# Transformer layer on one core: first slots reordered, low parts of the maps a slot later, last chunk run in two halves of 256 tokens

### What does this kernel compute?

```python
def attn(x):                                   # W_qkv 128 x 3072, W_f 64 x 64, W_out 1024 x 128
    q, k, v = split(x @ W_qkv)                 # 16 heads of 64 each
    q, k = relu(q @ W_f + b_f), relu(k @ W_f + b_f)
    kv = einsum('bhnd,bhne->bhde', k, v)
    out = einsum('bhnd,bhde->bhne', q, kv)
    out = out / (einsum('bhnd,bhd->bhn', q, k.sum(axis=2))[..., None] + 1e-6)
    return merge_heads(out) @ W_out + b_out

def ffn(x):                                    # W_exp 128 x 512, W_con 512 x 128
    h = butterfly(x @ W_exp + b_exp, up_weights)            # 9 stages of 2 x 2 products
    h = gelu(h + up_bias, exact)
    return butterfly(h, down_weights) @ W_con + b_con + down_bias

x = layernorm(x + attn(x))
x = layernorm(x + ffn(x))
```

### Which lines change?

It has four parts. (1) First slots: TensorE folds W_f into the key weights before it transposes x; it waits for the bias row only at the first key product's bias matmul; the folds into the query weights move from behind the first key product to behind the second; and the transposes of W_con and of the two halves of the value weights, which stood together in slot 1, go to slots 0, 1 and 2. (2) The low part of the first two maps of each batch that uses them (`m_lo`) is computed one slot later on VectorE; and the down steps 7 and 8 write a term to an SBUF tile in place of the attention bank, so that the first attention product waits for step 6 in place of step 8. (3) The last reciprocal stands ahead of the first layer norm of its slot. (4) The slots end at 42; chunk 5's last transposes and layer norm move from slot 43 to slot 42, and what remains of chunks 6 and 7 stands behind the slots. There the last chunk's copies, transposes, additions, layer norms, up product, down product and store run as two halves of 256 tokens, which use the desk and the spare bank in turn.

```diff
@@ -62,7 +62,9 @@
     RC = 2
     XBUF = 4
     X1BUF = 4
-    SLOTS = 48
+    SLOTS = 43
+    LAST = BATCH * CHUNKS - 1
...
         XT_SLOT[TILES * (b - 1) + 6] = (b, 1)
     ATTN_LAST = [ATTN_AT + (PAIRS // 2) * (n + 1) - 1 for n in range(ALLCH)]
-    ATT_T_SLOT = {ATTN_LAST[n] + 1: n for n in range(ALLCH)}
-    X1T_SLOT = {ATTN_LAST[n] + 2: n for n in range(ALLCH)}
+    ATT_T_SLOT = {ATTN_LAST[n] + 1: n for n in range(LAST)}
+    X1T_SLOT = {ATTN_LAST[n] + 2: n for n in range(LAST)}
     UPS = {}
     DOWN_SLOT = {}
...
+                               (6, [41, 41, 42, 42], None, None)]:
         for i in range(HT):
             UPS.setdefault(ups[i], []).append(HT * n + i)
-        DOWN_SLOT[down] = n
-        YT_SLOT[back] = n
+        if n < LAST - 1:
+            DOWN_SLOT[down] = n
+            YT_SLOT[back] = n
     WEIGHTS_SLOT = 16
 
 
     DOWN_STEP_SLOT = {1: 0, 2: 1, 3: 2, 5: 3, 6: 4, 7: 5, 8: 6, 9: 7, 10: 8}
     PS_STEP = 3
+    PS_LAST = 7
 
     BIAS_SLOT = {10: [0, 1], 11: [2, 3], 12: [4, 5], 13: [6]}
...
             ring_of[use] = len(ring_of)
-
-
-    desk_of = {("wq",): 0, ("v", 0): 1, ("v", 1): 2, ("wcon",): 3}
+    for use in [("down", LAST - 1), *[("up", HT * LAST + i, g) for g in range(2) for i in range(HT)],
+                ("down", LAST, 0), ("down", LAST, 1)]:
+        ring_of[use] = len(ring_of)
+
+
+    desk_of = {("wq",): 0, ("wcon",): 1, ("v", 0): 2, ("v", 1): 3}
+    WCON_SLOT = 0
+    V_SLOT = {1: 0, 2: 1}
     for s in range(SLOTS):
         order = []
         if s in KSUM_SLOT:
@@ -173,6 +183,10 @@
             order.append(("x1", X1T_SLOT[s]))
         for use in order:
             desk_of[use] = len(desk_of)
+
+    for use in [("attn", LAST, 0), ("x1", LAST, 0), ("y", LAST - 1), ("y", LAST, 0)]:
+        desk_of[use] = len(desk_of)
+    spare_of = {("attn", LAST, 1): 0, ("x1", LAST, 1): 1, ("y", LAST, 1): 2}
 
     xs_view = x.rearrange("b (t p) c -> b p t c", p=128)
...
@@ -442,13 +468,17 @@
             load_down(7)
             spread(0)
             load_down(8)
-            for n in range(1, ALLCH + 4):
+            for n in range(1, LAST + 4):
                 if n < ALLCH:
                     spread(n)
                 if n >= 4:
                     store_out(n - 4)
-            for i in range(2):
-                sp.wait_ge(s_out[i], 16 * (ALLCH // 2))
+            for g in range(2):
+                sp.wait_ge(s_yo, LAST + 1 + g)
+                sp.dma_start(out_view[LAST, :, 2 * g:2 * g + 2, :], y[:, LAST % 2, 2 * g:2 * g + 2, :])\
+                    .then_inc(s_out[LAST % 2], 16)
+            sp.wait_ge(s_out[0], 16 * (ALLCH // 2))
+            sp.wait_ge(s_out[1], 16 * (ALLCH // 2 + 1))
 
         @block.gpsimd
         def _(pool):
@@ -507,6 +537,22 @@
                 if s in YT_SLOT:
                     rstd_of(1, YT_SLOT[s])
 
+            def rstd_half(i, g):
+                tiles = slice(2 * g, 2 * g + 2)
+                pool.wait_ge(s_mv[i], QUADS * LAST + 2 * (g + 1))
+                g_ = nc.gpsimd
+                g_.tensor_tensor(var_eps[i][:, tiles], mean_var[i][:, tiles, 1], ln_eps[:, :].to_broadcast([128, 2]),
+                                 ALU.add).then_inc(s_ve[i], 1)
+                pool.wait_ge(s_ve[i], LAST + 1 + g)
+                g_.tensor_tensor(rstd[i][:, tiles], var_eps[i][:, tiles], minus_half[:, :].to_broadcast([128, 2]),
+                                 ALU.pow).then_inc(s_rs[i], 1)
+
+            rstd_half(0, 0)
+            rstd_half(0, 1)
+            rstd_of(1, LAST - 1)
+            rstd_half(1, 0)
+            rstd_half(1, 1)
+
         @block.tensor
         def _(pe):
...
@@ -565,6 +611,8 @@
                 cols = slice(half * CH, (half + 1) * CH)
                 dst = bank(("k", kt, half))[:, :]
                 split(dst, (xT_h[:, b % 2, tok], xT_l[:, b % 2, tok]), (wk_h[:, cols], wk_l[:, cols]), stop=False)
+                if kt == 0 and half == 0:
+                    pe.wait_ge(s_bfl, 1)
                 t_.matmul(dst, ones_r[:, :], bf_rows[:, :], start=False, stop=True).then_inc(s_made, 1)
 
             def project_q(i):
@@ -630,7 +678,7 @@
                     pe.wait_ge(s_dtaken, desk_of["maps", b, p // (PAIRS // 2)] + 1)
                 if a == 0:
 
-                    pe.wait_ge(s_dn, 3 * STAGES)
+                    pe.wait_ge(s_dn, 3 * PS_LAST)
                 elif p == 0:
                     pe.wait_ge(s_atc, a // PAIRS)
...
@@ -698,28 +746,22 @@
             pe.wait_ge(s_const, 2)
             transpose_weights(2, ring[0]).then_inc(s_wT, 1)
             transpose_weights(3, ring[1]).then_inc(s_wT, 1)
-            pe.wait_ge(s_xs[0], 16)
-            transpose_tiles(kx_ps[0], lambda i: xs[0][:, i, :]).then_inc(s_xp, 1)
             pe.wait_ge(s_wf, 32)
             pe.wait_ge(s_wTa, 1)
             fold_wf(2, attn_ps)
             pe.wait_ge(s_wTd, 1)
             fold_wf(3, spare_ps)
+            pe.wait_ge(s_xs[0], 16)
+            transpose_tiles(kx_ps[0], lambda i: xs[0][:, i, :]).then_inc(s_xp, 1)
             transpose_tiles(kx_ps[1], lambda i: xs[0][:, QUADS + i, :]).then_inc(s_xp, 1)
             transpose_weights(0, desk).then_inc(s_dmade, 1)
             transpose_weights(1, ring[2]).then_inc(s_wT, 1)
             pe.wait_ge(s_wh, 2)
             pe.wait_ge(s_wl, 2)
-            pe.wait_ge(s_bfl, 1)
 
             for s in range(SLOTS):
                 for kt in k_tiles(s)[:1]:
                     project_k(kt, 0)
-                if s == 0:
-                    pe.wait_ge(s_dtaken, desk_of["wq",] + 1)
-                    fold_wf(0, attn_ps)
-                    pe.wait_ge(s_wTa, 2)
-                    fold_wf(1, spare_ps)
                 if s == FIRST:
                     pe.wait_ge(s_wh, 4)
                     pe.wait_ge(s_wl, 4)
@@ -741,6 +783,12 @@
                     transpose_attn(ATT_T_SLOT[s])
                 for kt in k_tiles(s)[:1]:
                     project_k(kt, 1)
+                if s == 0:
+
+                    pe.wait_ge(s_dtaken, desk_of["wq",] + 1)
+                    fold_wf(0, attn_ps)
+                    pe.wait_ge(s_wTa, 2)
+                    fold_wf(1, spare_ps)
                 if s in YT_SLOT:
                     transpose_y(YT_SLOT[s])
                 for a in adds(s)[1:]:
@@ -750,8 +798,15 @@
                 for kt in k_tiles(s)[1:]:
                     project_k(kt, 0)
                     project_k(kt, 1)
+                if s in V_SLOT:
+                    take_desk(("v", V_SLOT[s]))
+                    transpose_weights(4 + V_SLOT[s], desk).then_inc(s_dmade, 1)
                 for kt in kx_tiles(s)[1:]:
                     add_kx(kt)
+                if s == WCON_SLOT:
+                    take_desk(("wcon",))
+                    pe.wait_ge(s_wffn, 32)
+                    transpose_tiles(desk, lambda i: wcon_raw[:, i, :]).then_inc(s_dmade, 1)
                 if s < NO_KEYS:
                     for i in q_steps(s)[1:]:
                         project_q(i)
@@ -765,14 +820,6 @@
                     bias_columns()
                 if s in XT_SLOT:
                     transpose_x(*XT_SLOT[s])
-                if s == 1:
-                    for grp in range(2):
-                        take_desk(("v", grp))
-                        transpose_weights(4 + grp, desk).then_inc(s_dmade, 1)
-                if s == 1:
-                    take_desk(("wcon",))
-                    pe.wait_ge(s_wffn, 32)
-                    transpose_tiles(desk, lambda i: wcon_raw[:, i, :]).then_inc(s_dmade, 1)
                 if s == 3:
                     pe.wait_ge(s_wout, 32)
...
@@ -787,6 +834,54 @@
                 if s in X1T_SLOT:
                     transpose_x1(X1T_SLOT[s])
 
+            def take_half(use):
+                if use[2] == 0:
+                    pe.wait_ge(s_dtaken, desk_of[use])
+                elif spare_of[use]:
+                    pe.wait_ge(s_staken, spare_of[use])
+                else:
+
+                    pe.wait_ge(s_dn, 3 * STAGES)
+
+            def transpose_half(use, src):
+                for i in range(2):
+                    last = t_.transpose(half_bank(use)[:, i * 128:(i + 1) * 128], src(2 * use[2] + i), ident[:, :])
+                last.then_inc(half_made(use)[0], 1)
+
+            for g in range(2):
+                take_half(("attn", LAST, g))
+                pe.wait_ge(s_atc, LAST + 1 + g)
+                transpose_half(("attn", LAST, g), lambda i: attnT[:, i * 128:(i + 1) * 128])
+            down(LAST - 1)
+            for g in range(2):
+                take_half(("x1", LAST, g))
+                pe.wait_ge(s_x1, LAST + 1 + g)
+                transpose_half(("x1", LAST, g), lambda i: x1[:, LAST % X1BUF, i, :])
+            for g in range(2):
+                for i in range(HT):
+                    use = ("up", HT * LAST + i, g)
+                    take_ring(use)
+                    if i == 0:
+                        pe.wait_ge(*half_taken(("x1", LAST, g)))
```

(141 more changed lines are left out.)

### Where does the old version spend its time?

The page is one execution under the profiler, slowest core; times in us unless marked ns, Lnnn a source line. Parts: engine busy times, 40 slices in busy tenths (PEclk is TensorE's granted clock), DMA queues, the critical chain, the costliest instruction groups (busy, mean ns, idle before and its releaser), DMA issues.

```text
span 349.4 us, 5085 instructions
## 1 busy us (share of the span) xinstructions
PE 321.5 (92%) x1825; PEld 222.5 (64%) x1825; DVE 227.2 (65%) x471; ACT 165.5 (47%) x273; POOL 77.6 (22%) x77
## 2 busy tenths in 40 slices
PE   4998999999799999999999999999999799999870
PEld 3855677766477767677777677577777466455440
DVE  2534999984979577756632876458638826575643
ACT  3532345444446464565564646365656543233340
POOL 4079599950000001101000110011001102111211
PEclk9999999999999999999999999999999999999996
DMA  6992353826502800720081005600370092190021
GB/s 178 289 265 62 120 180 122 258 108 159 144 2 65 181 0 5 175 68 3 6 217 23 0 2 130 144 2 3 89 185 2 4 215 58 45 248 12 0 61 31
DMA packets 25602, 33.73 MB, mean 97 GB/s; under 512 B 4169, under 2 KB 14441, under 8 KB 25577
## 3 DMA queue, kind: packets, MB, share of 16 engines
q1 hardware_dynamic: 25416, 33.38, 36.2%
q10 hardware_dynamic: 160, 0.03, 0.0%
HBM read 31.04 MB, written 2.36 MB: 96 GB/s over the span
## 4 chain that ended last, share of the span: by engine, by line
PE 77%; DVE 10%; DMA 4%; SPq 2%; issue 2%; POOL 2%; ACT 1%; POOLq 0%; DVEq 0%; ACTq 0%
PE ring L516 27%; PE kx_ps L588 14%; PE attn_ps L516 8%; PE ring L684 7%; PE ring L608 4%; PE attn_ps L638 4%; PE desk L525 4%; PE ring L568 4%; DMA x<-_L_ffn_down_weights_dram 2%; PE desk L622 2%; PE desk L597 2%; DVE qn L1061 2%; DMA xs<-in_L_attn_x_dram 2%; DVE stats L1070 1%; SPq L419 1%
## 5 line engine op out<-in xcount | busy, mean ns | idle before, releaser
L813 ACT ACTIVATE q<-ring,bf_col 128x512 f32<-128x512 f32 x64 | 43.9, 689 | 51.9 <-PE ring L516 51.4
L588 PE MATMUL kx_ps<-k,xs 128*128 128x512 f32 x128 | 60.2, 592 | 0.8 <-ACT k L806 0.8
L492 POOL TENSOR_TENSOR var_eps<-mean_var,ln_eps 128x4 f32<-128x4 f32 x16 | 7.5, 467 | 235.0 <-DVE mean_var L1074 235.0
L806 ACT ACTIVATE k<-ring 128x512 f32<-128x512 f32 x64 | 38.3, 599 | 32.6 <-PE ring L568 32.4
L1061 DVE TENSOR_TENSOR qn<-q,recips 128x512 f32<-128x512 f32 x64 | 42.2, 698 | 3.3 <-DMA recips<-recip_rows 3.3
L960 DVE TENSOR_TENSOR qn_l<-qn,qn_h 128x512 fp32r<-128x512 f32 x48 | 32.1, 680 | 15.2 <-ACT qn_h L799 15.1
L484 POOL TENSOR_TENSOR y<-hid,y_up 128x512 f32<-128x512 f32 x18 | 34.5, 1941 | 20.0 <-DMA hid<-in_L_ffn_up_weights_dram 19.2
L799 ACT ACTIVATE qn_h<-qn 128x512 fp32r<-128x512 f32 x48 | 29.6, 628 | 17.0 <-DVE qn L1061 17.0
L588 PEld LDWEIGHTS kx_ps<-k,xs 128*128 128x128 f32 x128 | 24.1, 189 | 19.2 <-issue 16.5
L516 PE MATMUL ring<-xT_h,wq_h 128*128 128x512 f32 x64 | 35.7, 557 | 0.0
L1033 DVE TENSOR_TENSOR k_total<-k_total,k 128x1024 f32<-128x1024 f32 x24 | 33.4, 1390 | 0.8 <-ACT k L806 0.6
(11 more groups left out here) (131 smaller groups left out, 555.7 us busy)
## 6 DMA issues: line engine op xcount, KB each, us to landing
recips<-recip_rows SPq DMA_DIRECT2D x64, 256.0 KB, 5.4
hid<-in_L_ffn_up_weights_dram SPq DMA_DIRECT2D x9, 512.0 KB, 4.8
x<-_L_ffn_down_weights_dram SPq DMA_DIRECT2D x9, 512.0 KB, 4.2
xs<-in_L_attn_x_dram SPq DMA_DIRECT2D x4, 512.0 KB, 6.7
out_dram<-y SPq DMA_DIRECT2D x8, 256.0 KB, 5.5
q<-in_L_attn_W_qkv_dram SPq DMA_DIRECT2D x2, 512.0 KB, 7.8
q<-in_L_attn_W_qkv_dram SPq DMA_DIRECT2D x2, 256.0 KB, 3.0
q<-in_L_attn_W_out_dram SPq DMA_DIRECT2D x2, 256.0 KB, 8.7
```

What stands on the lines that cost most here:

```text
L588: t_.matmul(kx_ps[half], xs[b % XBUF][:, t, :], k[kt % KRING][:, half * CH:(half + 1) * CH], start=t == 0, stop=t == TILES - 1).then_inc(s ...
L806: a_.activation(k[kt % KRING][:, half * CH:(half + 1) * CH], bank(("k", kt, half))[:, :], ACT.Relu).then_inc(s_taken, 1)
L813: a_.activation(q[:, i % QRING, :], bank(("q", i))[:, :], ACT.Relu, bias=bf_col[:, :])\
```

### How long did it take before?

| | us |
|---|---|
| median of three runs | 353.05 (352.67 to 353.06) |
| profiled execution, its own time | 351.33 |
| its span in the trace | 349.4 |
| TensorE matmul busy | 321.5 (92% of the span) |
| VectorE busy | 227.2 (65%) |
| ScalarE busy | 165.5 (47%) |
| GpSimd busy | 77.6 (22%) |
| TensorE's share of the chain of waits that ended last | 77% |

### Did it help?

Change in run time: -2.7%.

| | before | after |
|---|---|---|
| median, us | 352.86 (352.52 to 353.06) | 343.14 (342.35 to 344.24) |
| ratio to before | | 0.9728, interval 0.9699 to 0.9757 |
| profiled execution, us | 351.33 | 344.24 |
| its span, us | 349.4 | 342.4 |

The account below looks back on a forecast made before the run. TensorE, busy for 92% of the span, was taken to set the end, so only its idle time and the serial tail could gain: 353.05 - 6.5 - 1.5 = 345.0 us, range 342.8 to 348.0.

Parts of the forecast that it names:

- TensorE's idle time in front: Waits of TensorE ahead of and up to the first attention product that the change removes: 6.5 us together.
- the tail: Serial work behind TensorE's last product: copy, add, statistics and scaling in halves save about 2.0, 0.5 given back: gain 1.5 us.
- The bank: First attention product waits 2.5 us for the last down step to leave its PSUM bank; that wait goes.
- a slot more: Before the first attention product: VectorE gets one slot longer for the down steps that still use its bank; no separate size.
- The first slots: TensorE's waits for x, the first key product, the first kx product and three desk transposes shrink or go.
- 0.7 + 0.9 + 0.8 + 1.6: Gains in us: part of x's wait, first key product's wait, first kx product's wait, three transposes' wait for desk copies.
- The first two parts: Ahead of the first key product: 0.7 us of the wait for x, 0.9 us for low parts and bias row.
- 0.8 + 1.6: First kx product's 0.8 us wait for ScalarE filled by two folds; three transposes' 1.6 us wait for desk copies gone.
- I expect no new wait of size: In front, VectorE works densely but starts down steps some us earlier, so no sizeable new wait appears.
- they wait for nothing: Three transposes sharing the desk bank, spread over slots 0 to 2, lose their 1.6 us wait for its copies.
- The last reciprocal: Placed earlier, it moves a transfer that nobody waits long for: gain nothing.
- The other side: VectorE's down-step backlog returns the front gain as waits; half-width products and small operations cost 1 us: 354 us; slower 0.03.

### Why was the prediction right, and where it was not?

The kernel went from 352.86 to 343.14 us, 0.9728 of before. The forecast was 345.0 us, in a range of 342.8 to 348.0: right in direction, and 1.7 us too small a gain. It had two terms, 6.5 us for TensorE's idle time in front and 1.5 us for the tail, the serial work on the last 512 tokens.

**The main cause is that the first attention product no longer waits for its PSUM bank.** VectorE's last two down steps (the folding of the down matrix) used to write to that bank. In the traces TensorE idled 2.53 us ahead of that product before and not at all after, and the stretch around it, from the first to the third of the eight sums for the chunks' reciprocals ("norm products"), got 2.7 us shorter; of the 7.0 us between the two traced spans that is the largest part. With the bank alone given back to the two steps, the kernel took 347.1 us, 4.0 more. With the order of the first slots put back it took 346.9, 3.7 more; with the end put back 345.7, 2.6 more; with the maps' low part back in its slot 344.3, 1.1 more, not clear of the spread. These add up to 11.4 and not to 9.7: they are not independent, and each carries the spread of the runs.

**The bank (forecast 2.5 us; 2.7 in the traces before and after, 4.0 when put back; mechanism right).** The forecast read the wait of 2.5 us from TensorE's list and took it to go. It went. What a list of waits does not hold is the clock: with the bank given back the wait was 2.2 us, and the granted clock then stood at 0.50 for 3.4 us, which cost 1.6 more. So a wait of this length can cost nearly twice its own time. The traced execution of the kernel before has no such drop. Its timed executions took 1.2 to 1.7 us more than the traced one; whether they had it, which would explain most of what the forecast fell short by, no trace shows.

The forecast also held that VectorE would have "a slot more" for the last step. That did not free the bank in time: with VectorE's low part of the maps moved and the bank given back, the product still waited 2.2 us, where it had waited 2.5. VectorE itself now waited 1.98 us for the step's coefficients; the sync queue issues that load only behind the spreading of the first reciprocals. The bank's release from the two steps is what removed the wait.

**The first slots (forecast 0.7 + 0.9 + 0.8 + 1.6 = 4.0 us; 3.7 by the medians, less by the traces).** That the sum agrees with the medians is in part luck, for its parts do not hold. The first two parts, 1.6 us ahead of the first key product, cannot be told from the spread: that product started at 13.8 us before, at 12.7 after, at 12.8 with the order put back, and between 11.2 and 14.0 in the six traces that have the new order. Behind it the forecast had 0.8 + 1.6 = 2.4 us, and from the first to the seventh key tile the two traces differ by 1.0 us: 0.6 to the second tile, 2.8 to the fifth, and 2.4 lost again to the seventh. With the order put back the trace has the same 1.0 us. Where the untraced executions spent the rest of the 3.7 us is open.

**"I expect no new wait of size" failed, and with it "they wait for nothing" for the three transposes that were spread over the slots.** Those transposes and VectorE's copies behind them share one bank, the desk. Of the 2.4 us that came back from the fifth to the seventh key tile, 0.4 are a transpose that moved there, 1.4 are a wait, and 0.6 stand in no row of waits. The second copy of value weights now stood behind a down step and two sums of k on VectorE, and the next transposes needed the desk that it frees. The forecast had seen that VectorE works densely there, and judged by the down steps' start alone; it did not ask what stood ahead of each copy in VectorE's own order. With that one copy moved ahead of the two sums, the stretch took 8.3 us in place of 9.95, and 0.6 came back later; the median was 342.4 us against 343.1, intervals overlapping.

Those sums are slow just there. In the changed kernel's timeline two of them take 4.64 us while GpSimd works at the up steps, and one takes 1.22 us once GpSimd is done with them:

```profile
32.26 4.64 DVE L1151 TENSOR_TENSOR k_total<-k_total,k 128x1024 f32<-128x1024 f32 x2
...
85.11 1.22 DVE L1151 TENSOR_TENSOR k_total<-k_total,k 128x1024 f32<-128x1024 f32 x1
```

The Trainium skill, page "SBUF — State Buffer", section "SBUF: two separate sides", says that a VectorE operation with two SBUF inputs and a GpSimd operation that reads SBUF shut each other out for a whole instruction. The trace agrees, with 2.3 against 1.2 us for one sum; no run here took GpSimd's work away to show it by itself.

**The tail (forecast 1.5 us, measured 2.6 by the median with the end put back, 2.3 in the traces).** The compute chain went nearly as forecast: from the last norm product to VectorE's last scaling it took 53.9 us against 55.1, so 1.3 less. From the start of the last down product on it was 1.6 us less, and ahead of it 0.3 more. The forecast's own working was loose here: it took 2.0 us off four durations that add up to 3.4 and are halved, which is 1.7, and gave back 0.5. The step that failed is the store, which the forecast left out. From that last scaling to the end of the span it was 3.3 us before and 2.3 us after. Stored in one transfer, with all else in halves, it was 2.75 us, so 0.5 us is the split of the store. The other 0.5 us is open: in the kernel before, a DMA share of 0.07 went on for 0.4 us behind the rest of the store, and a packet of the queue for instructions fell into it; both are absent where the store was shorter, and no run separates them.

**The last reciprocal (forecast nothing).** It started at 288.6 us in place of 299.3, 6 us earlier than the rest of the kernel had moved. From the last norm product to the transposes of chunk 6's first layer norm TensorE took 27.8 us in both traces. No run put the reciprocal back alone.

**The other side (slower, 354 us) did not come.** Half-width up products did not cost more: they started 0.12 us apart where the full ones started 0.23 apart. VectorE's backlog came back as one wait of 1.4 us, not as all.

### What carries over to other kernels?

A wait taken from the critical engine's list is worth about its length only if what stands behind it on the other engines is free: 2.5 us of waiting for the bank brought 2.7, but spreading the three transposes (1.6 us of waits) left 0.4 us between the second and the seventh key tile. So for every instruction that is moved, read what now stands ahead of it in its own engine's order, and who needs the buffer that it frees. When a wait is removed by freeing a buffer, ask what else was late behind it: here a transfer's place in the queue would have brought the same wait back. In a serial tail count the store too, from the last write to the end of the span. And where executions of one kernel differ by 2 to 3 us, compare stretches between the same pieces of work, not whole spans.

### What did the hardware show that was not expected?

TensorE's granted clock halved behind some waits and not behind others. It was at 0.50 for 3.4 us in each of three traces: behind an idle time of 2.2 us ahead of the first attention product (the kernel with the bank given back), behind one of 2.2 us ahead of the transposes of x (the kernel with one store), and behind one of 2.1 us ahead of the transposes of the query weights (the kernel with the value copy moved). It stayed at 1.00 behind 2.5 us of idle in the kernel before and behind 1.4 and 1.7 us in the changed one. Each drop cost about 1.6 us. The Trainium skill, page "TensorE: Matmul & The Clock Gate", section "What's actually happening", has the clock at either 1.2 or 2.4 GHz and nothing between; the rows of 0.50 and 1.00 agree, and a row like 0.55 or 0.83 is a stretch that holds both. What decides on a drop behind one wait and not behind another, no run here separates.

The drops can make executions of one kernel differ: the traced execution with the value copy moved had one and took 345.04 us, where the four others took 341.70 to 342.74; those four have no trace. The start is another candidate. The first key product stood between 11.2 and 14.0 us in the six traces whose first slots have the same order; the one at 14.0 had part of a drop ahead of it.
